# Three steps of an attention sum weighed in one stretch of tiled matmuls, in place of two

## The edit

One line of the schedule. `steps[s][2]` is the number of the key tile within its sum, and `last_step` holds the last step of each sum. Before, steps 0 and 1 of a sum, 2 and 3, and so on are weighed together in the slot after the later one; now steps 0 to 2, 3 to 5, and so on. A sum's last steps are weighed in the slot after its last one, as before.

```diff
-        weigh_slot = [s + (1 if steps[s][2] % 2 or s in last_step else 2) for s in range(STEPS)]
+        weigh_slot = [s + min((-steps[s][2] - 1) % 3, last_step[sum_of[s]] - s) + 1 for s in range(STEPS)]
```

## The program it belongs to

```python
att = jnp.einsum('bhqd,bhkd->bhqk', q, k) * scale
att = jnp.where(causal[None, None], att, -jnp.inf)
y = jnp.einsum('bhqk,bhkd->bhqd', jax.nn.softmax(att, axis=-1), v)
attc = jnp.einsum('bhqd,bhkd->bhqk', qc, kc) * scale
y = y + jnp.einsum('bhqk,bhkd->bhqd', jax.nn.softmax(attc, axis=-1), vc)
```

## The kernel as it stood

| | before |
|---|---|
| time, median of 3 | 3405.95 us (3403.07 to 3409.41) |
| the profiled execution, its span | 3401.81 us, 3400.2 us |
| TensorE matmul busy | 3051.1 us (90%) |
| VectorE busy | 2094.9 us (62%) |
| ScalarE busy | 1667.3 us (49%) |
| GpSimd busy | 1823.0 us (54%) |
| the weighing's first and last matmul start | 1081.7 us, 2930.1 us |
| matmuls for the maxima (L1035) | 2816, mean 341 ns |
| maxima of the cross sums on VectorE (L1187) | 2048, mean 565 ns |

### One profiled run, no edit

The page is one execution under the profiler, slowest core; times in us unless marked ns, Lnnn a source line. Parts: engine busy times, 40 slices in busy tenths (PEclk is TensorE's granted clock), DMA queues, the critical chain, the costliest instruction groups (busy, mean ns, idle before and its releaser), DMA issues. The chain is left out here.

```text
span 3400.2 us, 60666 instructions
## 1 busy us (share of the span) xinstructions
PE 3051.1 (90%) x18229; PEld 1298.6 (38%) x18230; DVE 2094.9 (62%) x4127; ACT 1667.3 (49%) x3230; POOL 1823.0 (54%) x826
## 2 busy tenths in 40 slices
PE   6998998998998899999999999999999999587391
PEld 3444444444442333333333333333333333133150
DVE  5434433433437677787777777877777777077246
ACT  4232222222222567676666666666666676354012
POOL 2010010010004789897988889888979898632305
PEclk8999999999996999999999999999999999799695
DMA  5032032141146757544654665465547544443456
GB/s 189 25 139 83 32 142 73 44 142 61 55 155 140 211 111 155 124 103 111 149 113 99 135 134 116 104 144 124 111 102 156 126 99 94 136 153 111 161 173 210
DMA packets 208865, 411.97 MB, mean 121 GB/s; under 512 B 39103, under 2 KB 107633, under 8 KB 192562
## 3 DMA queue, kind: packets, MB, share of 16 engines
q1 hardware_dynamic: 179858, 244.67, 24.7%
q0 software_dynamic: 28704, 163.40, 21.6%
HBM read 174.92 MB, written 114.84 MB: 85 GB/s over the span
## 5 line engine op out<-in xcount | busy, mean ns | idle before, releaser
L973 POOL TENSOR_TENSOR pool_sum<-pool_sum,prob 128x2048 f32<-128x2048 f32 (+2 forms) x352 | 1429.0, 4060 | 202.2 <-ACT prob L1159 184.3
L1187 DVE TENSOR_REDUCE part_cross<-ps_max 128x1 f32<-128x400 f32 (+1 forms) x2048 | 1014.9, 565 | 291.8 <-PE ps_max L1035 288.8
L1159 ACT ACTIVATE prob<-ps_score 128x512 f32<-128x512 f32 (+4 forms) x1984 | 955.4, 572 | 419.2 <-PE ps_score L1050 317.5
L1035 PE MATMUL ps_max<-ks,qs 96*128 96x400 f16 (+5 forms) x2816 | 899.6, 341 | 26.8 <-DMA qs<-qc_scratch 15.8
L1050 PE MATMUL ps_score<-qs,ks 97*128 97x512 f16 (+4 forms) x2432 | 869.3, 368 | 36.2 <-issue 25.4
L1035 PEld LDWEIGHTS ps_max<-ks,qs 96*128 96x128 f16 x2816 | 275.8, 98 | 562.9 <-DVE part_cross L1187 291.9
L1187 DVE TENSOR_REDUCE part_self<-ps_max 128x1 f32<-128x512 f32 (+3 forms) x768 | 375.7, 548 | 118.7 <-PE ps_max L1035 81.6
L1069 PE MATMUL ps_y<-prob,vs 128*32 128x512 f32 (+4 forms) x3968 | 444.1, 561 | 0.0
L1050 PEld LDWEIGHTS ps_score<-qs,ks 97*128 97x128 f16 (+1 forms) x2432 | 240.4, 99 | 281.5 <-ACT prob L1159 101.5
L603 DVE SCALAR_TENSOR_TENSOR strips<-ps,b_heads,strips 128x512 f16<-128x512 f32 (+1 forms) x160 | 110.5, 703 | 197.3 <-ACT strips L509 197.0
L1159 ACT ACTIVATE pool_sum<-ps_score 128x512 f32<-128x512 f32 x256 | 139.9, 599 | 169.9 <-PE ps_score L1050 154.7
(11 more groups left out here) (250 smaller groups left out, 4286.2 us busy)
## 6 DMA issues: line engine op xcount, KB each, us to landing
dma_sum<-prob POOLq DMA_DIRECT2D x112, 1024.0 KB, 7.8
ks<-kc_scratch SPq DMA_DIRECT2D x51, 400.2 KB, 9.0
rec<-rec_scratch SPq DMA_DIRECT2D x256, 64.0 KB, 2.0
qs<-qc_scratch SPq DMA_DIRECT2D x102, 128.0 KB, 8.6
vs<-vc_scratch SPq DMA_DIRECT2D x17, 768.0 KB
kc_scratch<-strips SPq DMA_DIRECT2D x32, 400.2 KB, 3.0
vc_scratch<-v_out SPq DMA_DIRECT2D x48, 256.0 KB, 2.3
qs<-q_scratch SPq DMA_DIRECT2D x96, 128.0 KB, 4.8
```

Source lines behind the costliest of these rows:

```text
L973: pool.tensor_tensor(total[0:k, :, f:BANK], total[0:k, :, f:BANK], home(s)[0:k, :, f:BANK], ALU.add)\
L1035: last = pe.matmul(bank[:, 0:n_k], qs[a][p][0:HL, c, h, t * P:(t + 1) * P], ks[a][p][0:HL, h, k0:k0 + n_k], start=True, stop=True)
L1159: act.activation(home(s)[0:k, h, f:BANK], ps_score[0:k, n % SCORES, f:BANK], ACT.Exp, scale=SCALE / WEIGHT ** 2).then_inc(prob_ready, 1)
L1187: dve.tensor_reduce(part[a][:, u, i:i + 1], bank[:, 0:n_k], AX.X, ALU.max).then_inc(max_done, 1)
```

## Timing with the edit

New time over old: 1.0082, so slower.

The changed kernel takes 3433.70 us (median of 6, 3431.12 to 3437.74) against 3405.82 us for the kernel before (median of 6 too, 3403.07 to 3409.41): 27.9 us more, a ratio of 1.0082 (95% interval 1.0069 to 1.0095). The profiled execution took 3433.36 us.

What follows compares the result with a forecast made beforehand. In-order TensorE was taken to be held to VectorE's pace by four full banks, ScalarE nearly as close; 100 us of loss, about half kept, gave 50 us, saved stretches included: 3455 us, 8 times in 10 between 3405 and 3505.

Steps and rivals of the forecast that it cites:

- The main cause: Softmax attention stage: TensorE fills VectorE's four banks, then weighs three steps for about 2.7 us, longer than VectorE's backlog lasts.
- the saved stretches: Weighing in the 16 groups: 15 of 20 stretches stay in each, so 80 go, alone giving 20 us.
- The price of a stretch: TensorE's weighing: a stretch costs about 0.25 us with the entry, beyond 0.85 us for each step.
- nearly as close a limit: ScalarE, handed scores through three banks, at 0.511 us for each score, against VectorE's 0.491 us a maximum.
- The loss per step: Attention stage: near 0.2 us slower for each of about 33 steps in a group, 100 us over 16 groups.
- The halving that was to cover pauses: Denominator sums, masks and short steps let VectorE catch up, so about half the 100 us was kept: 50 us.
- GpSimd's later additions: GpSimd in the attention stage: its additions come later, but its idle time should absorb them; no size given.

Runs made afterwards that it cites:

- the last pair of runs: Kernel before and changed kernel, both with half the columns left out of each maximum on VectorE and each exponential on ScalarE: 3355.14 us without, 3358.63 us with the change.

## Review

### Why the prediction was right on the cause and the direction, and too large in size

The prediction was 3455 us, between 3405 and 3505 us, slower with a chance of 0.78; 3433.7 us was measured, against 3405.8 us before.

- **The main cause held: VectorE, fed through a ring of four PSUM banks, loses more at each longer stretch of weighing than the saved stretches give.** TensorE computes the scores for the maxima and weighs, in the order of the program. The forecast came from VectorE's pace of 0.49 us a maximum and its idle time of 0.9 us at each stretch of two steps. After the change VectorE idles 1.72 to 1.85 us at a stretch of three, and ahead of the stretch TensorE's matmuls for the maxima start 0.48 to 0.49 us apart, at VectorE's pace. Measured by the copies of `ps_y` that end them, 31 of the 32 cross sums together grew by 41.7 us. When each maximum was reduced over half of its columns only, in the kernel before and in the changed one, they grew by 11.4 us, and the change went from 28 us slower to 4 us faster (3376.87 us with it, 3380.84 us without). The Trainium skill says in "TensorEngine Tiling (Array Packing)", section "PSUM Bottleneck", that tiling speeds up TensorE but not the evacuation of PSUM. The trace agrees as far as it goes, a cross maximum on VectorE taking 565 ns in the mean before and 562 ns after; but the banks that filled here are those of the maxima, whose matmuls are not tiled. VectorE is busy for only 61% of the span, and still it sets TensorE's pace ahead of a stretch.
- **The price of a stretch, put at about 0.25 us, held.** With VectorE's work and ScalarE's work both halved, in both kernels, the change made each cross sum 0.48 us shorter in the median, and it saves two stretches there. The Trainium skill, in "TensorEngine Tiling (Array Packing)", section "Key Properties", says that a change of the tiling mode drains TensorE. A price of about 0.24 us for a stretch fits that, though no run here separates the drain from the exposed weight load.
- **ScalarE, fed through a ring of three banks and called nearly as close a limit, held too.** With VectorE's work halved alone, the cross sums were still 0.2 to 0.4 us longer with the change, and ScalarE ran twelve exponentials in 6.06 us without a pause between two stretches; with ScalarE's halved as well the sign turned. No run halved ScalarE's work alone, so its share in the kernel as it is stays open.
- **The loss per step was mis-sized: 0.2 us for each of about 33 steps in a group, 100 us in all, of which half was kept, 50 us.** The cross sums lost 1.2 and 1.4 us, 0.10 us a step, and only their 26 steps lost: the first self sum stayed at 11.9 us and the second, away from the loop's ends, at 24.1. 16 x 2.6 is 42 us. The sums behind the 0.2 us were a little off on both sides: 4.91 + 0.86 us for two steps is 2.89 us a step and not 2.86, and three steps, put at 9.2 us, took 9.03 us with fifteen maxima and 8.55 us, for the next three, with fourteen. The halving that was to cover pauses was a guess, and no run shows that pauses are what it stands for; it made up for the steps that were counted in excess. That 50 us came as near to the 27.9 us measured as it did is in this part luck.
- **The way back from 42 us to 28 was not foreseen.** The self sums became 11.1 us shorter together, 8.1 us of it in the second and 3.0 us in the first. Two groups form one pass of a loop, and at the end of each pass, within a second self sum, TensorE idles without a wait that the profile shows; five such pauses between 1300 and 2700 us held 25.4 us before and 18.7 us after. The first self sum, in some groups 12.5 us before, was 11.9 us throughout after. Why these became shorter was not tried. The last 3 to 4 us are only the choice of executions: the two that were profiled differ by 31.6 us and the medians by 27.9.
- **That GpSimd's later additions would be absorbed held in the kernel as it is.** After the change GpSimd begins a sum's additions later, as its first step is weighed later, but TensorE's waits for GpSimd's sums, 6.6 us in ten between 1300 and 2700 us before, were gone. When the first step of each sum was weighed as early as before, with as many stretches as in the change, the cross sums were still longer than before (39.29 and 39.06 against 38.91 and 38.12 us), though the first of the two had lost most of its excess, which stays open. That run took 3465.57 us, for another reason: a stretch of three steps came right ahead of the transposition of the maxima that the next group's scores wait for, and the second self sums grew by 41.9 us. Only with VectorE's and ScalarE's work halved did TensorE wait longer for GpSimd with the change, and then the change gained nothing (3358.63 us with it, 3355.14 us without, in overlapping ranges).

### What to carry to other kernels

Before you make a stretch in which one engine does nothing for its consumers, read in the trace how long a consumer works on once such a stretch has begun. Counting the banks flatters: four banks at 0.49 us each are 1.95 us, but VectorE worked on for only about 1.3 us, so that a pause of 1.9 us left it idle for 0.9 us and one of 2.7 us for 1.7 to 1.85 us. Where the producer goes at that consumer's pace between the pauses, as here, the idle time becomes its own. The saving (0.24 us a stretch) was real and became visible in the cross sums only when both consumers were made faster. To find the engine that limits, relieve it in both kernels, without and with the change, and compare the pairs, stage by stage, and not the single runs: here the time of the whole kernel turned to a gain while the cross sums still lost.

### What the runs showed of the hardware that was not expected

At the end of a pass of the loop TensorE stands idle with nothing shown that it waits for, 4.9 to 5.3 us in the kernel before and 3.6 to 3.8 us in the changed one, and its clock falls behind that. Windows of after (us, then busy us of each engine with instructions, PEclk, DMA share, GB/s):

```profile
1788.00:1792.00 4.00, 0.45 (x3) 0.34 (x4) 1.18 (x3) 0.03 (x1) 2.38 (x2) 1.00 0.16 39
1792.00:1796.00 4.00, 4.00 (x26) 1.46 (x25) 1.93 (x4) 2.12 (x4) 1.13 (x1) 0.57 0.17 55
```

In the four microseconds after the pause the granted clock is 0.57, near the lower level of 1.2 GHz (0.50 of 2.4 GHz), though TensorE was at 1.00 up to it. A pause thus costs more than its own length. The same is seen in the last pair of runs: behind the longer wait for GpSimd the sums of denominators took 1.61 and 1.96 us for eight matmuls, where 1.07 and 1.05 us were usual, in a window with a granted clock of 0.66.
